# Where the projection's first two operand pairs are loaded and split, in the last group of heads of a cross-attention and FFN kernel

### What is the reference?

```python
x = x + attention(layernorm(x), ctx, ctx, pos, mask, Wq, Wk, Wv, Wo)
x = x + (layernorm(x).reshape(-1, 1024) @ dequantize(qweight, qzeros, scales) + bias).reshape(x.shape)

def attention(query, key, value, pos, mask, Wq, Wk, Wv, Wo):
    q, k = rope(heads(query @ Wq)), rope(heads(key @ Wk))      # rope: q * cos + rotate_half(q) * sin
    v = heads(value @ Wv)
    scores = where(mask == 0, -1e9, q @ k.T / sqrt(128))
    return merge(softmax(scores) @ v) @ Wo                     # merged: 2048 x 4096, Wo: 4096 x 1024
```

### What does the change do?

The loads of the first two steps, before two left and two right operands in one place (unit 1), are issued one in each of the units 1 to 4. The high parts go from units 5 and 6, behind tail_high, to unit 4 ahead of query_hi and unit 5 ahead of tail_high. VectorE's and GpSimd's low parts go from units 6 and 7 to units 5 and 6, VectorE's also from behind inverse_sum to just behind masked. GpSimd's sum for the second step goes from unit 3 to unit 4.

```diff
@@ -465,9 +465,10 @@
                     p = (G - half * 8) * 2 + par
                     tail = last and par == 1
 
-                    if last and u8 == 1:
-                        load_step(0)
-                        load_step(1)
+                    if last and u8 in (1, 3):
+                        load_right(u8 // 2)
+                    if last and u8 in (2, 4):
+                        load_left(u8 // 2 - 1)
                     if b < 2 and not (last and par == 0) and not last:
                         src = wq[(2 * (p + 2) + b) % H] if switch else wq[G * 4 + (2 * par + 4 + b - 32 * half)]
                         sp.wait_ge(w_lo, G * 4 + (2 * par + b + 19))
@@ -508,19 +509,28 @@
                     load_step(3)
 
             def load_step(s):
+                load_left(s)
+                load_right(s)
+
+            def load_left(s):
                 m, p = s // PAIRS, s % PAIRS
                 if s < 2:
                     sp.wait_ge(x_lo, TT)
-                    sp.wait_ge(w_lo, 80)
                     for i in range(2):
                         sp.wait_ge(o_stored[i], (17 + s) * 32)
                     sp.wait_ge(sums_stored, (34 + 2 * s) * 16)
                 else:
                     sp.wait_ge(left_lo, s - 1)
-                    sp.wait_ge(right_lo, s - 1)
                 sp.dma_start(xring[s % 2][:, :].rearrange("d (h t) -> d h t", h=HALVES),
                              left_dram[M_LEFT[m]].rearrange("(h p) d b t -> p d h (b t)", h=HALVES)[p]
                              ).then_inc(left_in[s % 2], 16)
+
+            def load_right(s):
+                m, p = s // PAIRS, s % PAIRS
+                if s < 2:
+                    sp.wait_ge(w_lo, 80)
+                else:
+                    sp.wait_ge(right_lo, s - 1)
                 raw = wraw[s % 2]
                 blocks = raw[:, :].rearrange("p (j c) -> p j c", j=2)
                 if m == M1:
@@ -1008,6 +1018,8 @@
                     if switch and 3 <= u8 <= 6:
                         split_next(2 * u8 - 6)
                         split_next(2 * u8 - 5)
+                    if last and u8 == 4:
+                        step_hi(0)
                     if not (last and u8 >= 5):
                         i = (u8 + 3) % 4
 
@@ -1024,6 +1036,8 @@
                         elif not (first and u8 == 0):
                             act.wait_ge(squared, G * UPG + u8)
                         exponents(nG, nxt)
+                    if last and u8 == 5:
+                        step_hi(1)
                     if last and u8 <= 4 or not last:
                         if u8 > 0:
                             turned_hi(G, u8 - 1, first=first and u8 < 3)
@@ -1031,8 +1045,6 @@
                             turned_hi(G - 1, UPG - 1)
                     if tail:
                         tail_high(u8)
-                    if last and u8 in (5, 6):
-                        step_hi(u8 - 5)
                     if not (last and u8 == UPG - 1):
                         scaled(nG, nxt)
 
@@ -1351,6 +1363,8 @@
                         nxt, nG, nh = 0, G + 1, 1 if switch else half
                     if not (last and u8 == UPG - 1):
                         masked(nG, nxt, nh, fresh=first and u8 == 0 or last and nxt >= 6)
+                    if last and u8 in (5, 6):
+                        step_lo(u8 - 5)
                     if switch and u8 in (3, 5):
                         rest_of_next(2 * u8 - 6)
                         rest_of_next(2 * u8 - 5)
@@ -1373,8 +1387,6 @@
 
                         for b1 in range(2):
                             set_mask(2 * (u8 - 6) + b1, 1)
-                    if last and u8 in (6, 7):
-                        step_lo(u8 - 6)
                     if tail:
                         tail_low(u8)
 
@@ -1622,10 +1634,10 @@
                         combine(G * 4 + qq, qq % 2, u8 % 2, fresh=first and qq == 0)
                     if not (last and u8 >= 5):
                         query_lo(TILES[(u8 + 3) % 4], G * UPG + (u8 + 3))
-                    if last and u8 in (2, 3):
-                        right_summed(u8 - 2)
-                    if last and u8 in (6, 7):
-                        step_lo(u8 - 6)
+                    if last and u8 in (2, 4):
+                        right_summed(u8 // 2 - 1)
+                    if last and u8 in (5, 6):
+                        step_lo(u8 - 5)
 
             for m in range(3):
                 rope_sum(rope_tmp, q_rot, m + 1, q_sum)
```

### What did one profiled run look like?

The page is one execution under the profiler, slowest core; times in us unless marked ns, Lnnn a source line. Parts: engine busy times, 40 slices in busy tenths (PEclk is TensorE's granted clock), DMA queues, the critical chain, the costliest instruction groups (busy, mean ns, idle before and its releaser), DMA issues.

```text
span 2280.9 us, 33313 instructions
## 1 busy us (share of the span) xinstructions
PE 2227.9 (98%) x10562; PEld 1866.8 (82%) x10562; DVE 1376.6 (60%) x2535; ACT 1057.6 (46%) x2296; POOL 1383.0 (61%) x981
## 2 busy tenths in 40 slices
PE   8999999999999998899999999799999999999999
PEld 6888887888888887688888888678788888888887
DVE  4772574777777777677777777523777245453432
ACT  3232133767666765667666666523334333331000
POOL 1320554788888887688888888565564354364210
PEclk9999999999999999999999999999999999999999
DMA  6766674677788878778787788588555465452111
GB/s 249 267 223 221 240 254 166 207 238 243 244 250 248 246 246 255 239 233 248 240 254 243 247 252 250 157 308 283 188 185 165 147 198 156 154 191 83 47 47 47
DMA packets 300779, 476.71 MB, mean 209 GB/s; under 512 B 23552, under 2 KB 195872, under 8 KB 300704
## 3 DMA queue, kind: packets, MB, share of 16 engines
q1 hardware_dynamic: 286624, 440.12, 60.2%
q10 hardware_dynamic: 13312, 33.56, 3.7%
q0 software_dynamic: 768, 2.10, 0.3%
HBM read 303.70 MB, written 171.98 MB: 209 GB/s over the span
## 4 chain that ended last, share of the span: by engine, by line
PE 81%; POOL 5%; DVE 5%; DMA 4%; issue 3%; ACT 2%; SPq 1%; POOLq 0%; ACTq 0%; DVEq 0%
PE ps L238 19%; PE ps L240 18%; PE ps L239 18%; PE ps L781 8%; PE ps L782 8%; PE ps L783 8%; DMA sq_scratch<-scores 3%; POOL s_buf L1519 1%; POOL q_t L1579 1%; POOL rope_tmp L1519 1%; SPq L440 1%; POOL q_t L1568 1%; PE ps L805 1%; DVE rope_tmp L1134 1%; ACT wq_t L849 1%
## 5 line engine op out<-in xcount | busy, mean ns | idle before, releaser
L238 PE MATMUL ps<-act_t,wq_t 128*128 128x512 f32 x1280 | 502.0, 392 | 16.5 <-DVE act_t L1195 9.4
L239 PE MATMUL ps<-act_t,wq_t 128*128 128x512 f32 x1280 | 500.9, 391 | 0.0
L240 PE MATMUL ps<-act_t,wq_t 128*128 128x512 f32 x1280 | 499.1, 390 | 0.0
L1597 POOL TENSOR_TENSOR b_parts<-wraw,b_parts 128x512 fp32r<-128x512 f32 x112 | 197.8, 1766 | 267.0 <-ACT b_parts L997 267.0
L781 PE MATMUL ps<-b_parts,a_parts 128*128 128x512 f32 x896 | 349.7, 390 | 3.4 <-DVE rows L1414 1.9
L1579 POOL TENSOR_TENSOR q_t<-pt_raw,q_t 128x1024 fp32r<-128x1024 f32 x124 | 298.9, 2410 | 86.7 <-ACT q_t L975 85.2
L782 PE MATMUL ps<-b_parts,a_parts 128*128 128x512 f32 x896 | 348.9, 389 | 0.0
L783 PE MATMUL ps<-b_parts,a_parts 128*128 128x512 f32 x896 | 348.8, 389 | 0.0
L1302 DVE TENSOR_TENSOR a_parts<-xring,a_parts 128x1024 fp32r<-128x1024 f32 x112 | 148.7, 1328 | 304.9 <-ACT a_parts L992 304.9
L992 ACT ACTIVATE a_parts<-xring 128x1024 fp32r<-128x1024 f32 x112 | 118.9, 1062 | 391.5 <-PE ps L783 387.4
L238 PEld LDWEIGHTS ps<-act_t,wq_t 128*128 128x128 f32 x1280 | 241.7, 189 | 65.9 <-DVE act_t L1195 10.4
(11 more groups left out here) (131 smaller groups left out, 4372.2 us busy)
## 6 DMA issues: line engine op xcount, KB each, us to landing
sq_scratch<-scores SPq DMA_DIRECT2D x124, 512.0 KB, 4.7
pt_raw<-sq_scratch SPq DMA_DIRECT2D x496, 128.0 KB, 3.1
xring<-left_scratch SPq DMA_DIRECT2D x112, 512.0 KB, 3.9
left_scratch<-s_buf SPq DMA_DIRECT2D x64, 640.0 KB, 4.9
wraw<-in_L_xattn_Wq SPq DMA_DIRECT2D x64, 512.0 KB
wraw<-in_L_xattn_Wo SPq DMA_DIRECT2D x64, 512.0 KB, 4.8
v_scratch<-kv_t ACTq DMA_DIRECT2D x32, 512.0 KB, 3.2
k_scratch<-kv_t ACTq DMA_DIRECT2D x32, 512.0 KB, 5.0
```

The lines of the kernel that those rows point to most:

```text
L238: eng.matmul(dst, lh, rh, start=(k == first), stop=False)
L239: eng.matmul(dst, lh, rl, start=False, stop=False)
L240: mm = eng.matmul(dst, ll, rh, start=False, stop=(k == last))
L1597: pool.tensor_tensor(b_parts[:, s % 2, 1, :], wraw[s % 2][:, 0:NW], b_parts[:, s % 2, 0, :].bitcast(F32), ALU.subtract).then_inc(right_lo, 1)
```

### What were the times without the change?

| | before |
|---|---|
| time, median of 3 runs | 2278.1 us (2277.42 to 2279.24) |
| the profiled execution | 2282.69 us, span 2280.9 us |
| TensorE busy | 2227.9 us, 98% |
| GpSimd, VectorE, ScalarE busy | 1383.0, 1376.6, 1057.6 us |
| granted TensorE clock, mean | 0.996 of full speed |
| DMA | 209 GB/s over the span |

### Did it help?

New time over old: 0.9979, so close to no change.

| | before | after |
|---|---|---|
| median, 15 runs each in turn | 2279.07 us (2275.9 to 2284.74) | 2274.42 us (2269.0 to 2278.11) |
| ratio after to before | | 0.9979, 95% interval 0.9971 to 0.9986 |
| the profiled execution, its span | 2282.69, 2280.9 us | 2274.52, 2272.7 us |
| TensorE busy | 2227.9 us | 2227.3 us |
| granted clock, mean | 0.996 | 0.995 |

What follows compares the result with a forecast made beforehand. It took a chain through scores, ScalarE, the DRAM transposition, GpSimd and VectorE to bound the last group. Gains of 2, 1, 3 and 0.5 made 6.5 us, less 0.6: 2272.2 us, range 2267.5 to 2276.5.

Steps and rivals of the forecast that it cites:

- the outcome it thought likeliest, over 0.2%: Whole kernel: faster by over 0.2%, chance 0.65; within 0.2% had 0.30 and slower 0.05.
- That TensorE waits on a chain there, and that an earlier product moves the end by as much: Last group of heads: TensorE idle 3.1 and 9.3 us in two windows; starting the first product earlier moves the end equally.
- Spreading the burst of loads, 2 us: Unit 1's store, 6.90 us against 4.55, and 3 us queue hold: about 5 us off the chain, taken as 2 us.
- GpSimd's sum of the second right operand, moved off the chain, 1 us: Last group: the 1.26 us sum moves to where it costs about 0.3, giving 1 us.
- ScalarE's high parts, 3 us for moving both steps' out of the chain: Last group: 1.5 us a step, both moved into idle stretches of 3.01 and 1.83 us, giving 3 us.
- 3 + 0.5: Last group: 3 us from ScalarE's high parts, perhaps 0.5 us from VectorE's low part ahead of the last unit's split.
- The low parts that now touch the chain, 0.6 us off: Last group: low parts in their new places touch the chain, so 0.6 us is taken off the gain.
- The strongest way to the other side, loads that slow each unit's store: Units 1 to 4: each store slowed 2.35 us, 9.4 us replacing the early gain; later 4.5 us stays; time 2283.
- The granted clock, left out of the sum: Last group's stretch: granted clock 0.90, may rise a little; nothing counted for it.

### Why was the prediction right, and where its terms were off?

The main cause of the gain is that two separate delays left the chain of the last group of heads. The burst of loads no longer holds up the store behind it, which takes 3.9 us out of the stretch from ScalarE's query part of unit 2 to that of unit 4 (20.41 us before, 16.53 after). And ScalarE's high parts and VectorE's low part of the first step no longer delay VectorE's split of the turned probabilities, on which TensorE's last weighting waits. With the splits moved and the loads left in a burst, that is worth 2.2 us from unit 4's query part to this weighting, and in the changed kernel 1.0 us.

With the change made in full the kernel takes 0.9979 (0.9971 to 0.9986) of the time before, 4.8 us less. With the loads spread alone it takes 0.9989 (0.998 to 0.9998), 2.5 us less; with everything but the spread 0.9985 (0.9976 to 0.9995), 3.4 us less. The halves add up to 5.9 us by these ratios, and to 5.0 us by the medians (1.6 and 3.4), which agrees with the whole within the intervals. That each half gives something is shown by both its time and its stretch of the trace; that both together give more than one of them is shown by the traces only, as the intervals overlap.

The prediction was 5.9 us less, of which it gave 3 to the loads and GpSimd's sum and 2.9 to the splits; the time of 2274.42 us is inside its range. The traces show 3.9 and 1.0 for these, so the sum came nearer than its terms, which is luck: one was 0.9 too low and the other 1.9 too high. The gain of 0.21% lies on the edge of the outcome it thought likeliest, over 0.2%, and the interval, 0.14 to 0.29%, reaches across it.

- **That TensorE waits on a chain there, and that an earlier product moves the end by as much: right.** From ScalarE's query part of unit 2 to the product's first matmul the traces show 44.16 us before and 38.04 us after; from there to the end 809.80 and 810.02 us. That these two agree so well is in part chance, as TensorE lost about 2 us in each by different causes: before by waits for GpSimd and the clock, after by the clock alone. The better evidence is the pair with the loads alone and with the splits moved behind the burst: the product began at 1468.06 and 1464.55 us, and the rest took 807.64 and 807.65 us.
- **Spreading the burst of loads, 2 us: the mechanism right, the size too low.** The unit with ScalarE's wait behind that store, from the query part of unit 2 to that of unit 3, went from 12.24 to 8.26 us. With the transfers of the burst cut to a sixteenth and its six issues kept it took 9.57 us: the issues cost 1.3 us and the transfers 2.7 us, by one trace each. The prediction capped this term by the idle time of TensorE in one window, 3.1 us, and then took a further 1.1 off; the marks, which compare the same instruction, show what the window hid. The Trainium skill, in "DMA: Bandwidth & Descriptors", section "Queues, rings and completion order", says that on each DMA engine descriptors of a ring are consumed in ring order. The trace agrees, though it does not show what the store waited for: the store took 6.90 us when it was issued behind six full loads of the same queue, and 4.01 us behind six short ones.
- **GpSimd's sum of the second right operand, moved off the chain, 1 us: no gain of its own.** Where the burst stayed and the sum moved, the unit behind the long one was 0.88 us shorter (8.17 to 7.29), but the long one was 1.0 us longer, and the two together took 20.54 us for 20.41 before. In its new place the sum costs 0.16 us. With the loads spread each unit takes 8.25 to 8.27 us, as an undisturbed one does. The sum of this term and the one above was 3 us in the prediction, and the traces gave 3.9.
- **ScalarE's high parts, 3 us for moving both steps' out of the chain: the step that missed.** Moved alone they shortened the stretch from unit 4's query part to TensorE's last wait by 1.37 us (19.15 to 17.78), one step's worth. The second one gave nothing, because it had company: VectorE's low part of the first step, 1.40 us on the chain of that kernel, stood ahead of the same split. With the low parts moved as well the stretch was 16.98 us. So high and low parts together give 2.2 us, and the prediction had 3 + 0.5. In the changed kernel 1.0 us of this is left (18.15 us), because of the wait told below.
- **The low parts that now touch the chain, 0.6 us off: seen.** In the changed kernel VectorE's low part of the second step is on the chain with 1.49 us, and VectorE goes from it to a copy and the turned part's split with 0.08 us between. What it costs by itself was not measured.
- **The strongest way to the other side, loads that slow each unit's store: in part seen, and not decisive.** In the changed kernel's trace the stores of units 1 to 3 took 5.57, 6.44 and 4.54 us, and ScalarE waited 1.21 us for turned probabilities that had been in time before. With the loads spread alone, where everything up to the last of these stores is done in the same order, none took over 5.7 us and ScalarE did not wait. So this wait comes in one execution and not in another; how often it does in the changed kernel is not shown. The way as the prediction priced it, 2.35 us in each of four units, could not come in full: no store is left in unit 4, whose probabilities are turned on TensorE, and in units 1 and 2 what a store took longer did not lengthen the unit, which stayed at 8.26 us.
- **The granted clock, left out of the sum: as large as a term.** From TensorE's last wait to the first matmul of the product it took 4.60 us before, 3.36 after and 2.49 in the kernel with the burst and the moved splits, where the clock stayed at its upper level, 2.4 GHz. With the loads alone it also fell ahead of an earlier weighting, whose twelve matmuls took 5.12 us for 3.00. The time from unit 4's query part to the first matmul rose to 25.2 us from 23.75, although that kernel leaves the order of the work there unchanged but for the sum on GpSimd, which accounts for 0.16 us. In the pair of traces the clock's part up to the product is the 1.2 us between 4.60 and 3.36; with 3.9 and 1.0 us from above that is the 6.1 us. It is also a reason why one pair of traces is not the gain of the median.

Over many runs the clock does not explain the gain. The mean granted clock of all runs was 0.9951 in the kernel before (the 33 runs timed in turn with the experiments) and 0.9952 in the changed one (15 runs); one thousandth of the span is 2.3 us. It does blur the halves: the mean was 0.9945 with the loads alone and 0.9959 with the splits moved behind the burst. By an estimate from these means, up to 1.4 us of time was lost to the clock in the first and up to 1.8 us saved in the second, against the kernel before. Still open is whether the changed order of work itself makes such a difference in the clock, or whether it is scatter of 11 runs each.

### What carries over to other kernels?

Size a move by marks, the same instruction in both traces, and by what else waits beside the moved piece: where two engines' pieces precede one wait, as ScalarE's high part and VectorE's low part did here, moving one gave nothing and both had to move. A burst of loads ahead of a store that the chain waits for costs twice, in issues on the queue and in transfers (here 1.3 and 2.7 us). With the loads spread to one a unit, the unit took no longer than an undisturbed one. A gain of a few microseconds cannot be read from one pair of profiles: here 2.3 of 8.2 us had arisen before the change acts.

### What did the hardware show beyond the expected?

The clock of TensorE fell to its lower level (0.5 of full speed, 1.2 GHz) at different places in kernels with almost the same work: at 1466 us in the kernel before, at about 1461 and at 1641 in the changed one, at 1447 and 1464 with the loads alone, and nowhere near the product's start in the kernel with the burst and the moved splits. The idle time of TensorE ahead of the fall does not tell the cases apart. In the kernel before it fell within an idle time of 3.82 us; in the changed one 1.4 us of matmuls after one of 2.24 us; with the loads alone 1.4 us of matmuls after one of 2.08 us, and at the end of one of 3.49 us. But an idle time of 2.22 us at the same place of the kernel with the burst and the moved splits was followed by no fall, and of the five kernels with a wait of 1.9 us inside the product only the changed one shows a fall there. A matmul of 512 columns advanced the chain by 0.43 us at the lower level and by 0.23 us otherwise. The windows of the stretch in the kernel before and in that with the splits moved and the loads in a burst:

```profile
1466.00:1474.00 8.00, 7.50 (x24) 6.21 (x25) 3.46 (x5) 2.60 (x6) 2.56 (x2) 0.59 0.75 213
```

```profile
1462.00:1470.00 8.00, 7.94 (x39) 6.68 (x40) 2.67 (x4) 1.70 (x4) 1.95 (x3) 1.00 0.66 178
```

In 8 us the one shows 24 matmuls, the other 39.
